# A fused conditional block on one core: the last tile's chain in parts, gates ahead of values, norm and projections of the first half beside it, split value products, and no loop over batches

### Which function is being tuned?

```python
# x: (4, 512, 256) f32, one condition vector of 64 per batch; FF = 1024, HID = 1024, 16 heads of 16
x = layernorm(x) * w + b ; x = (x + tanh(cond @ lin_w.T + lin_b)) * w + b         # L0
down = relu(x @ Wd_b.T + bd) ; x = x + down @ Wu_b.T + bu     # L1, Wd_b and Wu_b made from cond
h = x * (scale * rsqrt(mean(x*x) + eps)) ; u = h @ up_w.T                          # L2
val, gate = split(u) ; h = val * gelu(gate)
hq = round(h * 127 / max|h|) / (127 / max|h|)                  # per token
x = hq @ ternary(down_w).T + x
n = gamma * rmsnorm(x) + beta ; q, k, v = n @ W_q.T, n @ W_k.T, n @ W_v.T          # L3
x = x + a_alpha * (softmax(0.25 * q @ k.T) @ v) @ W_o.T
n = gamma2 * rmsnorm(x) + beta2
x = x + f_alpha * ((silu(n @ gate_w.T) * (n @ hidden_w.T)) @ out_w.T + out_b)
```

### Which lines change?

The diff does the following. `up` makes the gate ahead of the value, each with a signal of its own. The last tile (t = 3) is quantised, turned, copied and multiplied in two parts, whose first is rounded by VectorE and whose second by ScalarE, with a bank for each part. Squares and norm of tiles 0 and 1, their turn, and the first-half projections (`project_first`, first all terms with the high part of the input, then those with the low part) stand beside the last tile's chain, and ScalarE's squares, square root and copy of tile 2 stand ahead of the last rounding. The values are formed as split products from the same input as the projections; GpSimd makes their two weight parts once. The put-off slices move to other banks, without copies; `kept_hidden(0)` goes behind the projections. Some idle matmuls go. Maximum tiles run up to one further ahead, and the turn of the maxima of group 1 is one step later. The loop over batches 1 and 2 becomes straight code on all engines.

```diff
-TURN_MAX = (8, 8, 8)
+QT_BANK = (4, 7)
+TURN_MAX = (9, 8, 8)
 HEADS_BANK = (7, 4)
 TURN_HEADS = 12
...
             n = G * T * g + k
-            return min(NU, FIRST_MAX + n + min(n, 6) // 2)
+            return min(NU, FIRST_MAX + n + min(n, 8) // 2)
         NSPLIT = len(splits)
         def quantised_parts(t):
-            return ((0, slice(0, 512)), (1, slice(512, FF))) if t == T - 1 else ((0, slice(0, FF)),)
+            return (range(FT // 2, FT), range(FT // 2)) if t == T - 1 else (range(FT),)
         def staged(n):
...
             sp.wait_ge(d_base, 1)
             sp.wait_ge(e_prm, 1)
-            sp.dma_start(vow[:, :, :], vo_w).then_inc(vow_in, 16)
+            for k in range(2):
+                sp.dma_start(vow[:, k, :].rearrange("p (c d) -> p c d", c=C), vo_w[:, :, D * k:D * k + D]
+                             ).then_inc(vow_in, 16)
...
+            def value_weights():
+                pool.wait_ge(d_hyp, 2)
+                pool.wait_ge(vow_in, 16 * 2)
+                pool.sem_inc(keys_free, 1)
+                pool.tensor_copy(v_hi[:, :, :].rearrange("p c d -> p (c d)"), vow[:, 0, :]).then_inc(pool_ready, 1)
+                pool.wait_ge(pool_ready, POOL_READY + 1)
+                pool.sem_inc(keys_free, 1)
+                pool.tensor_tensor(v_lo[:, :, :].rearrange("p c d -> p (c d)"), vow[:, 0, :],
+                                   v_hi[:, :, :].rearrange("p c d -> p (c d)"), ALU.subtract).then_inc(pool_ready, 1)
+            value_weights()
             def kept_product(b):
                 pool.wait_ge(a_kept_copy, b * 3 - 2)
                 pool.wait_ge(p_kept_lo, b * KEPT - 2)
                 pool.sem_inc(keys_free, 1)
-                pool.tensor_tensor(hh[:, 0, :], sg[:, 0, :], gate_raw, ALU.mult).then_inc(p_kept_hh, 1)
+                pool.tensor_tensor(hh[:, 0, :], sg[:, 0, :], hidden_raw, ALU.mult).then_inc(p_kept_hh, 1)
...
                 pool.wait_ge(keys_lo_in, b * 16 + 16)
+                pool.wait_ge(e_v, b * 2 + 2)
...
+            for b in range(1, B):
                 batch(b)
...
             def batch(b, last, first=False):
                 def rounded(t):
                     s.wait_ge(d_scale, b * T + t + 1)
-                    for _, cols in quantised_parts(t):
-                        s.activation(hbuf[:, t % 2, cols], hbuf[:, t % 2, cols], ACT.Identity,
-                                     scale=stat[:, SQ, t:t + 1], bias=magic).then_inc(a_round, 1)
+                    part = quantised_parts(t)[-1]
+                    cols = slice(P * part[0], P * part[-1] + P)
+                    s.activation(hbuf[:, t % 2, cols], hbuf[:, t % 2, cols], ACT.Identity,
+                                 scale=stat[:, SQ, t:t + 1], bias=magic).then_inc(a_round, 1)
                 def qt(t):
-                    s.wait_ge(e_qT, b * T + t + 1)
                     if t >= 2:
                         s.wait_ge(e_y, b * T + t - 1)
-                    s.activation(qT8[:, t % 2, :, :].rearrange("p f n -> p (f n)"), bank[4].bitcast(BF16),
-                                 ACT.Copy).then_inc(a_qT, 1)
+                    for k, part in enumerate(quantised_parts(t)):
+                        s.wait_ge(e_qT, b * (T + 1) + t + k + 1)
+                        cols = slice(P * part[0], P * part[-1] + P)
+                        s.activation(qT8[:, t % 2, part[0]:part[-1] + 1, :].rearrange("p f n -> p (f n)"),
+                                     bank[QT_BANK[k]].bitcast(BF16)[:, cols], ACT.Copy).then_inc(a_qT, 1)
                 s.wait_ge(d_rs2, b + 1)
                 for t in range(T):
                     for j in range(2):
                         n = 2 * t + j
-                        s.wait_ge(e_vg, b * 8 + n + 1)
+                        s.wait_ge(e_vg, b * 16 + 2 * n + 1)
                         if n >= 2:
                             s.wait_ge(d_h, b * 8 + n - 1)
                         s.activation(gl[:, n % 2, :], bank[2 * (n % 2) + 1], ACT.Gelu,
                                      scale=stat[:, RS2, t:t + 1]).then_inc(a_gelu, 1)
                         if j == 0 and t >= 1:
                             rounded(t - 1)
+                        if n == 6:
+                            s.wait_ge(d_h, b * 8 + 7)
+                            s.wait_ge(d_x3, b * T + 1)
+                            square((0,), x3_tok, squares["attention"], SS, a_ss3)
                         if first:
                             late_weights(n)
-                    if t >= 1:
+                    if 1 <= t < T - 1:
                         qt(t - 1)
+                s.wait_ge(d_x3, b * T + 2)
+                square((1,), x3_tok, squares["attention"], SS, a_ss3)
                 s.activation(warm[:, :], eps6, ACT.Sqrt)
-                rounded(T - 1)
-                s.wait_ge(d_x3, b * T + 2)
-                square((0, 1), x3_tok, squares["attention"], SS, a_ss3)
                 s.wait_ge(a_ss3, b * T + 2)
                 root(slice(0, 2), SS, SDN, a_sd3)
+                qt(T - 2)
+                rounded(T - 1)
                 qt(T - 1)
-                s.wait_ge(d_x3, b * T + 3)
-                square((2,), x3_tok, squares["attention"], SS, a_ss3)
-                half_affine(b, 0, e_n1T, 0, Q_GA, Q_BA, inp[0], a_h3)
-                s.wait_ge(d_x3, b * T + 4)
-                square((3,), x3_tok, squares["attention"], SS, a_ss3)
+                def first_half(k):
+                    for c in range(C):
+                        s.activation((inp[0] if k == 0 else fT)[:, c, 0:HALF], bank[0][:, HALF * c:HALF * c + HALF],
+                                     ACT.Identity, scale=prm[:, Q_GA + c:Q_GA + c + 1],
+                                     bias=prm[:, Q_BA + c:Q_BA + c + 1]).then_inc(a_h3, 1)
+                s.wait_ge(e_n1T, b * 2 + 1)
+                first_half(0)
...
                 def quantised(t):
                     if t >= 2:
-                        v.wait_ge(e_qT, b * T + t - 1)
-                    for k, cols in quantised_parts(t):
-                        v.wait_ge(a_round, b * (T + 1) + t + k + 1)
+                        v.wait_ge(e_qT, b * (T + 1) + t - 1)
+                    parts = quantised_parts(t)
+                    for part in parts:
+                        cols = slice(P * part[0], P * part[-1] + P)
+                        if part is parts[-1]:
+                            v.wait_ge(a_round, b * T + t + 1)
+                        else:
+                            v.wait_ge(d_scale, b * T + t + 1)
+                            step(v.tensor_scalar(hbuf[:, t % 2, cols], hbuf[:, t % 2, cols], stat[:, SQ, t:t + 1],
+                                                 MAGIC, ALU.mult, ALU.add))
                         v.tensor_scalar(q16[:, t % 2, cols], hbuf[:, t % 2, cols], MAGIC, 127.0, ALU.subtract,
...
                     for j in range(2):
                         n = 2 * t + j
                         v.wait_ge(a_gelu, b * 8 + n + 1)
+                        v.wait_ge(e_vg, b * 16 + 2 * n + 2)
                         if t >= 2 and j == 0:
                             v.wait_ge(d_q, b * (T + 1) + t - 1)
                         v.scalar_tensor_tensor(hbuf[:, t % 2, 512 * j:512 * j + 512], bank[2 * (n % 2)],
...
                             v.tensor_scalar(first_amc, am, 1e-5, 1.0 / 127.0, ALU.max, ALU.mult).then_inc(d_am, 1)
                         if j == 0 and t >= 1:
                             quantised(t - 1)
+                            if t >= 2:
+                                down_out(t - 2)
                         if n in (1, 2) and not first:
                             output(b, n - 1, d_part)
                         if first:
...
                     v.wait_ge(d_amc, b * T + t + 1)
                     v.reciprocal(sq, amc).then_inc(d_scale, 1)
                     v.tensor_scalar(dq, amc, wstat[:, 1:2], None, ALU.mult).then_inc(d_dq, 1)
-                    if t >= 2:
-                        down_out(t - 2)
                 def norm(k, h, src, xn, rooted, signal):
...
-                def kept_in(k, src, dst):
-                    v.wait_ge((e_kept_gate, e_kept_hidden)[k], b * KEPT - KEPT + 1)
-                    v.tensor_copy(dst, src).then_inc(d_kept_in, 1)
+                quantised(T - 1)
+                norm(0, 0, x3_tok, xn3, a_sd3, d_xn3)
                 down_out(T - 2)
-                quantised(T - 1)
-                if not first:
-                    kept_in(0, bank[7], gate_raw)
-                norm(0, 0, x3_tok, xn3, a_sd3, d_xn3)
-                if not first:
-                    v.wait_ge(d_q, b * (T + 1) + T + 1)
-                    kept_in(1, bank[2], hh[:, 0, :])
                 down_out(T - 1)
+                norm(0, 1, x3_tok, xn3, a_sd3, d_xn3)
                 lo_parts(b * 2, a_h3, inp[0], inp[1], d_h3, slice(0, HALF))
-                norm(0, 1, x3_tok, xn3, a_sd3, d_xn3)
                 lo_parts(b * 2 + 1, a_h3, inp[0], inp[1], d_h3, slice(HALF, L))
...
             def up(n):
```

(146 more changed lines are left out.)

16 lines of the change are left out of this document (3 added, 13 removed).

### What did one profiled run look like?

How to read it: one execution, slowest core, us unless ns; L and a number is a source line. 1 busy time by engine, 2 the same in 40 slices (tenths; PEclk the granted TensorE clock), 3 DMA queues, 4 the chain that set the end, 5 groups by cost and what they waited for, 6 DMA issues and landing times.

```text
span 717.4 us, 10125 instructions
## 1 busy us (share of the span) xinstructions
PE 635.3 (89%) x3495; PEld 424.1 (59%) x3495; DVE 419.2 (58%) x842; ACT 395.4 (55%) x755; POOL 88.8 (12%) x115
## 2 busy tenths in 40 slices
PE   3855898999989999999988899999889999999896
PEld 1412677544458778644477668644478777454585
DVE  0331985687265664977264564977265757872444
ACT  1322768056773565467764375557755484568610
POOL 1003310211000001810000001710000005310000
PEclk9975999999999999999999999999999999999999
DMA  8998630521000004420000004320000005220000
GB/s 257 376 361 271 193 104 30 112 40 30 2 0 1 2 1 95 99 45 3 2 1 3 1 2 107 85 46 2 1 1 0 1 1 112 53 46 2 1 0 31
DMA packets 34484, 45.14 MB, mean 63 GB/s; under 512 B 4736, under 2 KB 27392, under 8 KB 34304
## 3 DMA queue, kind: packets, MB, share of 16 engines
q1 hardware_dynamic: 29728, 31.32, 15.5%
q0 software_dynamic: 3488, 10.49, 5.2%
q10 hardware_dynamic: 1216, 2.66, 1.4%
HBM read 28.45 MB, written 3.15 MB: 44 GB/s over the span
## 4 chain that ended last, share of the span: by engine, by line
PE 60%; DVE 13%; ACT 10%; DMA 8%; issue 6%; SPq 2%; ACTq 1%; DVEq 0%; POOL 0%; POOLq 0%
PE psum L1285 27%; PE psum L1527 8%; PE psum L1516 7%; PE psum L1473 7%; DVE mx L1110 7%; DMA arena<-in_hyp_w 3%; ACT arena L595 2%; DMA early_pieces<-in_hyp_w 2%; PE psum L1366 2%; DMA kst<-split 2%; PE psum L1555 1%; ACT kst L595 1%; ACT act L595 1%; PE psum L1373 1%; PE psum L1539 1%
## 5 line engine op out<-in xcount | busy, mean ns | idle before, releaser
L1110 DVE TENSOR_REDUCE mx<-psum 128x1 f32<-128x512 f32 x256 | 160.3, 683 | 39.5 <-PE psum L1473 39.5
L795 ACT ACTIVATE arena<-psum 128x512 f32<-128x512 f32 x256 | 140.9, 601 | 68.7 <-PE psum L1516 67.5
L1285 PE MATMUL psum<-act,ghw_hi 128*128 128x512 f32 (+1 forms) x288 | 89.5, 376 | 3.1 <-DVE act L921 2.5
L1473 PE MATMUL psum<-kst,qst 96*128 96x512 f32 x192 | 79.5, 438 | 3.3 <-DMA kst<-split 1.6
L1516 PE MATMUL psum<-qst,kst 98*128 98x512 f32 x192 | 77.6, 424 | 1.8 <-ACT arena L795 1.8
L1285 PE MATMUL psum<-upw_hi,kst 128*128 128x512 f32 x256 | 72.4, 404 | 4.7 <-issue 4.2
L444 POOL DMA_DIRECT2D kst<-split x36 | 18.0, 504 | 440.9 <-DMA kst<-split 398.0
L1527 PE MATMUL psum<-arena,vals 128*17 128x512 f32 x512 | 67.4, 598 | 1.4 <-ACT arena L795 1.0
L1285 PEld LDWEIGHTS psum<-act,ghw_hi 128*128 128x128 f32 x288 | 51.9, 188 | 14.9 <-DVE act L921 4.7
L1473 PEld LDWEIGHTS psum<-kst,qst 96*128 96x128 f32 x192 | 35.9, 188 | 41.4 <-DVE mx L1110 32.1
L1285 PEld LDWEIGHTS psum<-upw_hi,kst 128*128 128x128 f32 x256 | 47.1, 191 | 14.9 <-issue 5.3
(11 more groups left out here) (192 smaller groups left out, 1114.8 us busy)
## 6 DMA issues: line engine op xcount, KB each, us to landing
early_pieces<-in_hyp_w SPq DMA_DIRECT2D x17, 512.0 KB, 8.7
arena<-in_hyp_w SPq DMA_DIRECT2D x15, 512.0 KB, 8.5
qst<-split SPq DMA_DIRECT2D x72, 64.0 KB, 3.5
kst<-split POOLq DMA_DIRECT2D x36, 128.0 KB, 3.6
arena<-in_x SPq DMA_DIRECT2D x4, 512.0 KB, 3.5
arena<-in_up_w POOLq DMA_DIRECT2D x8, 256.0 KB, 5.1
arena<-in_gh_w POOLq DMA_DIRECT2D x8, 256.0 KB, 3.3
out_x<-arena SPq DMA_DIRECT2D x8, 256.0 KB, 2.1
```

Of the source, the lines that this page charges most:

```text
L795: s.activation(probs[:, kb % 2, i, :], bank[3 + n % RING], ACT.Exp).then_inc(a_p, 1)
L1110: v.reduce_max(mx[:, g % 2, col:col + 1], bank[u % RING], AX.X).then_inc(d_max, 1)
L1285: ins = pe.matmul(dst, lhs(a, c), rhs(z, c), start=start and n == 0, stop=stop and n == len(terms) - 1, skip_group_check=skip)
L1473: pe.matmul(bank[u % RING], qst[g % 3][0:KROWS, i, P * t:P * t + P], keys_of(g)[0:KROWS, i // 2, :], start=True, stop=True).then_inc(e_max, 1)
```

### How long did it take before?

| | before |
|---|---|
| time, median of 3 | 719.21 us |
| profiled execution, time / span | 719.22 us / 717.4 us |
| TensorE matmuls busy | 635.3 us (89%) |
| VectorE busy | 419.2 us (58%) |
| ScalarE busy | 395.4 us (55%) |
| GpSimd busy | 88.8 us (12%) |
| maxima on VectorE, L1110, 256 of 683 ns | 160.3 us |
| share of the chain that ended last: TensorE, VectorE, ScalarE, DMA, issue | 60%, 13%, 10%, 8%, 6% |
| mean granted clock of TensorE | 0.978 of full |

### What was expected?

The prediction took TensorE to bound the kernel, busy for 635.3 of 717.4 us. Its terms of 14, 5, 3 and 4 us summed to 26 us; less 5 us taken off, it gave 698 us, with a range of 690 to 709.

### Faster or slower?

New time over old: 0.9641, so faster.

The changed kernel takes 693.58 us (median of 4, 691.32 to 697.42) against 719.55 us for the kernel before on the same chip: ratio 0.9641, 95% interval 0.9594 to 0.9687, 26 us less. The profiled execution took 697.42 us (span 695.6), the slowest of the four, so its trace shows 21.8 us of the gain and not 26.

The account below looks back on a forecast made before the run.

Parts of the forecast that it names:

- Tail: Between the feed-forward and the maxima: shorter last-tile chain and less TensorE work, 3.5 us per batch, 14 us in all.
- the last down product 2.4 us earlier: In the tail: gates first, rounding shared with VectorE, and copy and products in halves start this product about 2.4 us earlier.
- the second turn no longer queues, about 1 us: In the tail: the second turn no longer waits behind projections, about 1 us of the 3.5 us per batch.
- The values as three split products: In the tail: 12 matmuls at about 0.12 us against 1.89 us for the plain ones, nearly even.
- Gates first: In the tail: with the gate product ahead of the value product, the last gelu starts 1.4 us earlier.
- Turn of the maxima: TensorE waits 8.1 us for maxima ahead of a turn; one maximum tile more ahead saves 5 us, as VectorE is loaded.
- First quantised tile: TensorE waits 6.4 us for quantised tiles; the earlier gelu shortens some 1 us per batch at the first tile, 3 us.
- Loop: Between the loop's two passes: issue gaps of 3.06 and 1.13 us, which straight code has not, 4 us.
- waits that would not nest: New waits will not all nest; with ScalarE's table load and tile 2 copy, 5 us taken off the summed gain.
- the table load ahead of the rounding: ScalarE loads its square-root table ahead of the last rounding; part of the 5 us taken off the summed gain.
- The other side: Straight code makes engines wait for instructions, fewer idle matmuls lower the tail's clock: 25 us lost, 722 us; chance of slower 0.05.

### Why was the prediction right, and which of its steps missed?

**The main cause.** The changed kernel takes 693.58 us for 719.55. TensorE bounds it (90% busy), and the change takes work, waits and slow matmuls out of TensorE's own line at three places: the tail behind the feed-forward (11.3 us less over four batches), the wait for the maxima inside attention (7.8 us), and the pass from one loop iteration to the next (about 6 us, 6.9 when the loop was put back alone). In the runs told below the kernel before took 720.3 to 720.8 us. The largest is the tail, where two things were needed together. The chain of the last tile over VectorE and ScalarE is shorter, so its last product starts 2.3 us earlier, and TensorE has less to do meanwhile: a put-off slice (1.4 us) and idle matmuls (0.94 us) left. With idle matmuls of 2.34 us per batch (1.87 in the first) put back in their place, the tail grew by 2.0 us a batch (1.5 in the first), 7.5 in all, and the kernel took 700.48 us. With the chain made longer instead, by the value product ahead of the gate product or by the last tile in one piece, it grew by 1.4 or 1.55 us a batch at an undisturbed clock. What the work alone would have given in the old order was not tried. Nor were ScalarE's new order, the two VectorE copies of 0.68 us that went from this chain, and the new order of the projections undone alone.

**Tail: forecast 14 us, measured 11.3, less 1.7 us in the first batch's keys stage.** The mechanism, a chain and TensorE's own work shortened together, was right. I had put the last down product 2.4 us earlier; it came 2.3 us earlier. The mis-sized term is "the second turn no longer queues, about 1 us": the second-half projections start 12.69 us behind the start of the last up product (420.49 against 407.80) for 15.54 before (274.41 against 258.87), 2.85 us earlier, so that term gave 0.5. Batches 1 to 3 gained 3.0 us each and the first only 2.3: there ScalarE reached the copy of tile 2 0.7 us later and TensorE waited 1.74 us for it, and the forecast had priced all batches alike. Between 415.33 and 420.49 TensorE has no gap for a dependency, so its own work fills that stretch. The values as three split products came out even, as forecast: 1.50 us (418.99 to 420.49) for 1.53 (272.88 to 274.41). The put-off slice that moved cost no time in its new place: from the end of the projections to the first maximum tile it is 6.4 to 6.5 us before and after in batches 1 to 3. Four idle matmuls (0.94 us) had gone from there, and the rest of the slice went into the wait for the transfer of the keys.

**Gates first.** The forecast gave this step as the reason why the chain shortens by 1.4 us. Alone on the kernel before it moved the tail by 0.1 us, as ScalarE then waited 1.10 us for the turn of tile 2. Taken out of the changed kernel it cost the tail 1.4 us in the one batch whose clock stayed full and 1.9 to 2.6 in the others, where slow matmuls came on top, and the kernel took 702.44 us. It pays in the tail only with the reordering of ScalarE. With the last tile whole and all else as changed the kernel took 700.14 us, 1.55 us more in the tail of batches 1 to 3. These costs are not to be added: each is what is lost when a chain in balance with TensorE's work is made longer at one place.

**Turn of the maxima: forecast 5 us, measured 7.8.** I took off a share because VectorE is loaded there. With the old lead put back alone the kernel took 700.95 us, the scores took 7.1 us more in all and the wait was 8.0 us again: nothing had paid for its going.

**First quantised tile: forecast 3 us, measured 0.94 and 0.66 us** in the stages of batches 1 and 3, where no loop gap covers it; batch 0 was 0.6 us longer, within its scatter. With gates first alone on the kernel before, batches 1 to 3 gained 2.6 us, part of it in the gaps of the loop. The term was a little high.

**Loop: forecast 4 us, measured about 6, or 6.9 with the loop put back.** The step that failed is "an issue gap of 3.06 us and one of 1.13; straight code has neither: 4 us". It priced the gap alone. With the loop put back alone the kernel took 700.89 us, and the stage 6.9 us more: a gap of 4.52 us, then groups of four matmuls that took 1.86 and 1.91 us for 1.10, at a granted clock of 0.50 of full. In the kernel before the granted clock was 0.50 of full at 396 to 398 us, the lower of its two levels. The Trainium skill, page "TensorE: Matmul & The Clock Gate", section "What's actually happening", says that the clock follows how busy the array has been of late; the trace agrees. The Trainium skill's page "Runtime: NRT & Kernel Launch", section "Instruction fetch mechanics", says that a taken branch whose target isn't among the prefetched pages stalls for its fetch; the trace agrees in so far as TensorE waited 4.52 us for nothing that the profile shows and VectorE, in the kernel before, 3.09 us up to 393.3 us.

**The sum.** The terms made 26 us, and the medians differ by 26.0, with an interval of 22.5 to 29.2. I then took off 5 us for waits that would not nest and for the table load ahead of the rounding, and gave 698. The stages without the start differ by 25.3 us. Scores gave 2.8 us more than forecast, and loop and first tile together 0.8 more (7.8 for 7). The tail gave 2.7 less, and the first batch's keys stage took 1.7 that no term held. So losses of 4.4 us did come, close to the 5 taken off, and the undiscounted sum is right by luck: two low terms made up for them. The table load itself did not hold up the last rounding. It did hold up the copy of tile 2, which came 0.9 us behind its turn in the third batch, and TensorE waited for that copy 1.7 us in the first batch and some 0.56 in each of the others, 3.4 us in all, part of the tail's shortfall.

**The other side.** I had feared waits for instructions in longer straight code and a falling clock with fewer idle matmuls, 25 us lost in all; 698 and 25 make 723, not the 722 that the forecast gave. The first did not come: in batches 1 to 3 the stages agree within 0.1 us, but for the longer last one, and instruction transfers fell from 31 and 21 packets to 28 and 17. The second came once: in the first batch's keys stage the 14 idle matmuls took 5.07 us, not 3.47 as before, at a granted clock of 0.72 over 129 to 135 us. Of five other profiles with the same code there, three showed 3.48 to 3.51 us and two 5.07 and 5.08. So the change does not bring it in every run. The gap ahead of these matmuls is 1.84 us with the change and 1.52 before; whether that decides it was not tried.

### What carries over to other kernels?

Where TensorE bounds a stage, ask first what it executes between the producer and the consumer that could stand ahead of the next transfer's wait. A moved slice of 1.4 us cost nothing there in place of 0.94 us of idle matmuls, while 2.34 us of matmuls put back ahead of the consumer cost 2.0. Once the engines are in balance, every lengthening shows but for some 0.3 us, and a shortening alone may show nothing, as gates first on the old order did. An idle gap on TensorE is to be priced with the slow matmuls behind it. A wait for a loaded engine may still be free to remove, by order alone: VectorE was busy for 33.7 of the 52.4 us of batch 1's scores, and one maximum tile more ahead took the wait from 8.1 to 1.3 us over four batches. Look at who waits, not at who is busy.

### What did the runs show of the hardware?

- At the loop's turn TensorE had gaps of 4.19 us in two pieces (before) and 4.52 us (loop put back). Behind either the granted clock was 0.50 of full for a time, and groups of four 512-column matmuls took 1.39 us in the first case, 1.86 and 1.91 in the second, for 1.10. With the loop put back, gap and slow matmuls together cost 6.9 us.
- The clock also fell behind a single wait for ScalarE's copy: with the values first, eight matmuls of 256 columns took 1.80 and 1.91 us for 1.03 in two batches that had a wait of 1.96 us, and 1.82 us in the first batch behind one of 2.44 us. In the last batch the wait of 1.96 us left the clock at 1.00. The same code, the same wait, two outcomes.
- The first batch's 14 idle matmuls lie on the way to the first maximum tile: behind a gap of 1.84 to 1.86 us they took 3.5 us in three profiles and 5.07 or 5.08 in three, and the stage 6.6 or 8.2 us.
- Time up to the first up product varied between 79.45 and 83.79 us over eight profiles, while most stages behind it repeat to 0.1 us in batches 1 to 3. Stages, not spans, had to be compared.
